# Attention row sums taken from the value product, small loads on two queues, and expert weighting shared between two engines in the last batch

## The chip, the core and the metric

One core of one Trainium2 chip runs the kernel. Its engines work side by side, each through its own list of instructions in order, and wait for each other with semaphores: TensorE (PE; its weight loads are listed apart as PEld), VectorE (DVE), ScalarE (ACT), GpSimd (POOL) and SyncE (SP), which here only starts DMA transfers. ScalarE starts transfers too. The metric is the device time of one execution in microseconds.

## What is computed

Eight samples of 1024 image tokens and 77 text tokens, 64 channels each, go through three layers. All arithmetic is float32.

```python
def _L0_tok_ref(...):                  # image tokens only
    q = x @ Wq + bq; k = x @ Wk + bk; v = x @ Wv + bv
    scores = jnp.einsum('btd,bsd->bts', q, k)
    retained = jnp.einsum('bts,bsd->btd', d_gamma_batched * scores, v)
    y = retained @ Wo + bo
    return jnp.where(y >= 0, y, prelu_a * y)
...
h = jnp.concatenate([h, txt], axis=1)
h = h + _L0_attn_ref(_layernorm(h), ...)   # softmax((x Wq^T)(x Wk^T)^T / 8) @ x
h = h + _L0_ffn_ref(_layernorm(h), ...)
# ffn: rmsnorm, causal attention (4 heads, 2 key heads, rope), rmsnorm,
# router: top 2 of 8 experts, out += weight_e * ((silu(f @ w1_e.T) * (f @ w3_e.T)) @ w2_e.T)
```

What matters below: the values of the second layer are the layer-normed rows `x` themselves, so their 64 channels sum to zero; and every expert's hidden rows are multiplied by a router weight for each token.

## The kernel before

The work of one sample (a batch in the code) is cut into five sides. **x** is the first layer and the second one: `split`, `turn`, `project`, `mix` (16 steps of the gated product), `norm`, `maxima` and 27 `attend` steps. **u** is the third layer's first norm, projections and rope. **y** is the causal attention, **v** the output projection, second rmsnorm and router, **w** the experts: 33 tiles `u` (3 chunks of tokens by 11 groups of 128 hidden rows). A sixth side, **s**, sets up weights and gates once (`first_loads`, `first_sets`, `first_products`, `first_weights` and the `setup_...` functions).

The order in which the sides take turns is a string of numbers, `TURNS_OF_A_BATCH` (L1961): `u4 v1 w3` means four steps of u, one of v, three of w. The string is gone through ten times; `BEHIND` (L1971) says how many steps each side starts late. Every engine runs its part of each step in this one order. So the sides of about three samples are interleaved, with only x at the start and only y, v and w of the last sample at the end.

**Attend steps.** For each chunk of 384 tokens (the last has 334) nine tiles of keys are gone through: PE makes scores (L698, L699 through `both`), ACT takes their exponential into `ring_a` (L954), and PE multiplies in `xv` (L839), which leaves the 64 weighted channels in two halves on PSUM bank `XO`. The softmax's denominator is summed apart: for tiles 1 to 8, POOL adds the exponentials up in `sums` (L1298, 8 adds a chunk, 24 a batch). `turn_back` then turns the result with a product by `fold` (L817, three a chunk) and sums `sums` over its partitions with a product by a column of ones (L818, three a chunk); VectorE divides (L1131, L1136) and adds to H, which is H2 (L1141).

**Experts.** For a tile, PE makes two products (L698, L699), ACT takes the silu of the first (L1604), VectorE multiplies it by the second (L1840), POOL multiplies by the router's weights (L1951), which SP has fetched as rows spread over partitions (L1886), and PE multiplies by w2 (L1489), for up to four tiles at a time, two tiles after their own products. `e_hid` counts POOL's tiles.

**Start.** SP starts all small weight loads one after the other (L452), ACT the first four gate tiles (L502). PE and VectorE begin with `first_products` and `first_weights`, which wait for all 15 small loads of group `tok`; then come the turns, first four `gates` steps of s, then x. At the end of x of a batch SP waits for H2 and starts the next sample's loads (L1855, L1856), since they overwrite what x used.

Of the kernel before, what the change touches and what calls it, by code (L numbers as in the profile page):

```python
# [7 lines left out]
ALU = mybir.AluOpType  # L8
# [3 lines left out]
P = 128  # L12
# [3 lines left out]
NT = 9  # L16
# [4 lines left out]
NC3 = 3  # L21
# [15 lines left out]
def early_fusion_kernel(nc, x, txt, gamma, tWq, tbq, tWk, tbk, tWv, tbv, tWo, tbo, prelu_a, aWq, aWk,  # L37
# [3 lines left out]
    with ctx:  # L41
# [61 lines left out]
        ones = sb("ones", [P, 1])  # L103
# [29 lines left out]
        sums = first.take(P, 2, CW)  # L133
# [24 lines left out]
        xv = sb("xv", [P, NT, C])  # L158
# [71 lines left out]
        at_added = sem("at_added", 24)  # L230
# [66 lines left out]
        e_hid = sem("e_hid", 33)  # L297
        e_part = sem("e_part", 33)
# [58 lines left out]
        def added(n):  # L357

            return (NT - 1) * (n // NT) + max(n % NT, 1)

# [53 lines left out]
        p_tok = sem("p_tok")  # L414
        p_in = sem("p_in")
# [17 lines left out]
        COUNT = {"tok": 0, "in": 0, "set": 0, "chain": 0}  # L433
# [13 lines left out]
        def first_loads(sp):  # L447
# [15 lines left out]
            load(stage[0:C, 2, 0:C], tWv, "tok")  # L463
            load(stage[0:C, 2, C:P], tWo, "tok")
            load(attn_f[:, 0:C], aWq, "tok")
            load(attn_f[:, C:P], aWk, "tok")
            load(bv_c[:, :], col(tbv), "tok")
            load(bo_row[:, :], row(tbo).broadcast_to([P, C]), "tok")
            load(a_c[:, :], prelu_a.broadcast_to([P, 1]), "tok")
# [30 lines left out]

        def load_gate(act, t):
            act.dma_start(gate_rows[t % 4], gamma[t * P:(t + 1) * P, :]).then_inc(p_g[t % 4], 16)  # L502
# [5 lines left out]
        def first_sets(pool):  # L508
# [8 lines left out]
            put(ones[:, :], 1.0)  # L517
# [8 lines left out]
        def first_products(pe, banks):  # L526
            pe.wait_ge(p_id, 16)
            pe.wait_ge(p_tok, 16 * COUNT["tok"])
            banks.fill(0, p_dv, 2)
            pe.transpose(PS[0:C, 0, 0:C], stage[0:C, 2, 0:C], ident[0:C, 0:C]).then_inc(p_pe, 1)  # L530
            pe.wait_ge(p_dv, 2)
            banks.fill(1, p_dv, 3)

            pe.matmul(PS[:, 1, 0:C], tok_f[:, 0:P], stage[0:C, 2, C:P], start=True, stop=True)
            pe.matmul(PS[:, 1, C:P], tok_f[:, P:2 * P], attn_f[:, C:P], start=True, stop=True)
            pe.matmul(PS[:, 1, P:P + C], tok_f[:, 256:384], stage[0:C, 2, C:P], start=True, stop=True).then_inc(p_pe, 1)

        def link(dve, ins):
            COUNT["chain"] += 1
            ins.then_inc(p_ch, 1)  # L540
            dve.wait_ge(p_ch, COUNT["chain"])

        def parts(dve, w, cs, src):
# [1557 lines left out]
```

## Time and profile before

| | us |
|---|---|
| median of 3 runs (lowest to highest) | 1406.84 (1406.66 to 1409.05) |
| the profiled execution, its own time | 1409.9 |
| its span, first to last instruction | 1407.2 |
| PE busy in the span | 1289.3 (92%) |
| DVE busy | 988.6 (70%) |
| POOL busy | 802.9 (57%) |
| ACT busy | 724.6 (51%) |

The profiled execution lies 3.06 us above the median, and 2.7 us of it lie outside the span. Busy time of PE counts a stretch in which matmuls are under way, so it is an upper value for the work. The page's chain of work that ended last gives PE 56% of the span, POOL 18%, DVE 9%.

### The profile page before, as it was taken

To read this page: it belongs to the slowest core of one execution; us is meant where nothing else is said; L and a number is where in the kernel's file an instruction comes from. 1 tells how busy PE (TensorE), PEld (TensorE's weight loads), DVE (VectorE), ACT (ScalarE), POOL (GpSimd) and SP (SyncE) were. 2 spreads that over 40 slices of the span, in tenths; PEclk is the share of its full clock that TensorE was granted. 3 is DMA by queue.
4 is the path that set the end of the run, shared out by engine and by line. 5 is a ranking of instruction groups with operands and counts; after the bars stand their busy time and mean duration, and the time that the engine had idled before them with its cause. 6 is when DMAs were issued, how large, how long until landed. Compare 5 with 4: busy or idle time off the path is not lost.

```text
span 1407.2 us, 23482 instructions
## 1 busy us (share of the span) xinstructions
PE 1289.3 (92%) x8155; PEld 931.9 (66%) x8155; DVE 988.6 (70%) x2103; ACT 724.6 (51%) x1456; POOL 802.9 (57%) x816
## 2 busy tenths in 40 slices
PE   4686899899998999999999999999998999989876
PEld 4464667686776757676766867677676866667554
DVE  2444957896769856897759866798577967699253
ACT  3333365554655465553655456554654646652742
POOL 1634345875287653866277652866458652873245
PEclk9888999999999999999999999999999999999999
DMA  6000000320013100230003200131003200121022
GB/s 176 21 1 8 1 1 1 102 68 21 1 40 95 48 9 1 75 91 17 9 10 107 66 9 1 47 107 29 9 2 91 78 22 2 36 90 49 9 94 87
DMA packets 65389, 60.85 MB, mean 43 GB/s; under 512 B 30457, under 2 KB 64185, under 8 KB 65273
## 3 DMA queue, kind: packets, MB, share of 16 engines
q1 hardware_dynamic: 64120, 55.17, 13.6%
q10 hardware_dynamic: 1152, 4.19, 0.8%
q8 instruction: 65, 1.06, 0.3%
q14 instruction: 52, 0.42, 0.1%
HBM read 56.79 MB, written 2.55 MB: 42 GB/s over the span
## 4 chain that ended last, share of the span: by engine, by line
PE 56%; POOL 18%; DVE 9%; issue 8%; ACT 6%; DMA 2%; SPq 1%; POOLq 0%; ACTq 0%; DVEq 0%
PE PS L698 12%; PE PS L699 10%; POOL region L1298 9%; PE PS L1348 6%; PE PS L1489 5%; POOL ring_y L1951 5%; PE PS L1402 5%; PE PS L1386 5%; PE PS L759 4%; PE PS L693 3%; DVE nmp_y L1638 2%; ACT ring_y L1539 2%; POOL st_u L1269 1%; PE PS L839 1%; DMA ring_y<-w_rows 1%
## 5 line engine op out<-in xcount | busy, mean ns | idle before, releaser
L1951 POOL TENSOR_TENSOR ring_y<-ring_y 128x384 f32<-128x384 f32 (+3 forms) x264 | 275.2, 1060 | 143.2 <-DVE ring_y L1840 116.2
L1539 ACT ACTIVATE ring_y<-PS 128x668 f32<-128x668 f32 (+5 forms) x288 | 182.2, 665 | 92.6 <-PE PS L1386 90.7
L1282 POOL TENSOR_TENSOR ring<-ring,gT 128x512 f32<-128x512 f32 x128 | 163.9, 1302 | 88.3 <-ACT ring L914 88.3
L1604 ACT ACTIVATE ring_y<-PS 128x384 f32<-128x384 f32 (+3 forms) x264 | 123.0, 478 | 175.8 <-PE PS L699 167.5
L698 PE MATMUL PS<-fT,w_s 128*128 128x384 f32 (+2 forms) x528 | 186.4, 354 | 0.4 <-DVE nmp_y L1638 0.2
L1638 DVE TENSOR_REDUCE nmp_y<-PS 128x2 f32<-128x736 f32 (+4 forms) x176 | 167.2, 993 | 27.7 <-PE PS L1348 26.1
L1298 POOL TENSOR_TENSOR region<-region,ring 128x384 f32<-128x384 f32 (+2 forms) x168 | 168.0, 1000 | 22.2 <-POOL region L1298 0.9
L699 PE MATMUL PS<-fT,w_s 128*128 128x384 f32 (+2 forms) x528 | 175.7, 334 | 0.0
L1840 DVE TENSOR_TENSOR ring_y<-PS,ring_y 128x384 f32<-128x384 f32 (+3 forms) x264 | 137.4, 533 | 44.9 <-ACT ring_y L1604 41.1
L1348 PE MATMUL PS<-kT,qT 128*128 128x368 f32 (+5 forms) x480 | 140.3, 379 | 4.6 <-DVE region L1065 1.8
L1489 PE MATMUL PS<-ring_y,w_s 128*64 128x384 f32 (+2 forms) x528 | 109.3, 504 | 33.4 <-POOL ring_y L1951 33.4
L698 PE MATMUL PS<-qa,ka 128*128 128x384 f32 (+2 forms) x344 | 136.1, 396 | 3.6 <-ACT qb L943 2.6
L1386 PE MATMUL PS<-qT,kT 128*128 128x334 f32 (+2 forms) x576 | 132.6, 332 | 1.2 <-ACT qT L1515 0.7
L954 ACT ACTIVATE ring<-PS 128x384 f32<-128x384 f32 (+3 forms) x216 | 91.1, 477 | 78.7 <-PE PS L699 77.2
L698 PEld LDWEIGHTS PS<-fT,w_s 128*128 128x128 f32 (+1 forms) x528 | 99.6, 189 | 38.6 <-issue 30.9
L914 ACT ACTIVATE ring<-PS 128x512 f32<-128x512 f32 x128 | 74.5, 601 | 95.9 <-PE PS L759 55.0
L1386 PEld LDWEIGHTS PS<-qT,kT 128*128 128x128 f32 x576 | 91.7, 189 | 38.7 <-issue 15.1
L1348 PEld LDWEIGHTS PS<-kT,qT 128*128 128x128 f32 x480 | 85.0, 188 | 37.9 <-DVE nmp_y L1638 16.5
L1111 DVE TENSOR_REDUCE nmp<-PS 128x1 f32<-128x367 f32 x216 | 101.5, 532 | 11.9 <-PE PS L699 10.9
L1919 POOL TENSOR_SCALAR_AFFINE_SELECT ring_y<-ring_y 128x512 f32<-128x512 f32 (+1 forms) x72 | 52.3, 727 | 100.6 <-ACT ring_y L1539 100.1
L1402 PE MATMUL PS<-ring_y,vv 128*32 128x334 f32 (+5 forms) x1152 | 101.4, 423 | 8.5 <-POOL ring_y L1919 4.2
L699 PEld LDWEIGHTS PS<-fT,w_s 128*128 128x128 f32 (+1 forms) x528 | 100.0, 189 | 1.3
(241 smaller groups left out, 2704.8 us busy)
## 6 DMA issues: line engine op xcount, KB each, us to landing
ring_y<-w_rows SPq DMA_DIRECT2D x48, 192.0 KB
ring_y<-w_rows SPq DMA_DIRECT2D x24, 167.0 KB
ring_y<-w_rows SPq DMA_DIRECT2D x16, 189.0 KB
ring_y<-w_rows SPq DMA_DIRECT2D x16, 186.0 KB
ring_y<-w_rows SPq DMA_DIRECT2D x16, 135.0 KB
ring_y<-w_rows SPq DMA_DIRECT2D x16, 132.0 KB
ring_y<-w_rows SPq DMA_DIRECT2D x16, 129.0 KB
qp<-in_L_tok_d_gamma_batched ACTq DMA_DIRECT2D x4, 512.0 KB, 4.3
```

The lines of the kernel that those rows point to most:

```text
L698: pe.matmul(o, lhs[0], rhs[0], start=True, stop=False)
L699: return pe.matmul(o, lhs[1], rhs[1], start=False, stop=True)
L1282: pool.tensor_tensor(ring[:, n % 6, :], ring[:, n % 6, :], gT[:, n % NTI, half(n // NTI)], ALU.mult)\
L1298: pool.tensor_tensor(total, ring_a[0:key, (n - 1) % 8, 0:wide] if jt == 1 else total, ring_a[0:key, n % 8, 0:wide], ALU.add).then_inc(at_a ...
L1348: m = pe.matmul(PS[:, k, 0:wide], qT[:, p, tile(t)], kT[:, g, wide * j:wide * j + wide], start=True, stop=not last)
L1386: m = pe.matmul(PS[:, k, o:WIDTH[c]], kT[:, g, tile(jt)], qT[:, p, c * CW + o:c * CW + WIDTH[c]], start=True, stop=True)
L1402: pe.matmul(PS[32 * n:32 * n + 32, YO, keep:WIDTH[c]], vv[0:key, jt, n // 2, :], ring_y[0:key, 4 * (v // 2 % 3) + n, keep:WIDTH[c]], start ...
L1489: pe.matmul(PS[C * h:C * h + C, YO, 0:WIDTH[c]], w2_s[0:GW[i], i, :], hid[0:GW[i], (NG * c + i) % HIDS, 0:WIDTH[c]], start=(i == h), stop= ...
L1539: act.activation(heads_of(u // 2)[0:key, :, p, keep:WIDTH[c]], PS[0:key, k:k + 2, keep:WIDTH[c]], ACT.Exp, scale=HD ** -0.5).then_inc(bx_e ...
L1638: dve.tensor_reduce(dst, PS[:, k:k + 2, 0:(wide if t else P)], AX.X, ALU.max, negate=True)\
L1840: dve.tensor_tensor(ring_y[0:gw, u % 4, 0:wide], PS[0:gw, k, 0:wide], ring_y[0:gw, u % 4, 0:wide], ALU.mult)\
L1951: pool.tensor_tensor(hid[0:gw, u % HIDS, 0:wide], ring_y[0:gw, u % 4, 0:wide], hid[0:gw, u % HIDS, 0:wide], ALU.mult)\
```

## The change

Four things change.

1. `xv` gets a 65th column of ones, set once by POOL in the setup. The value product takes columns 1 to 64, so its last output row is the softmax's denominator, and channel 0 is dropped. `turn_back` multiplies by `fold_a`, which has 65 columns: its column 0 gives minus the sum of channels 1 to 63, columns 1 to 63 the channels, and column 64 the denominator. POOL's adds, the products by `ones`, `sums`, and the waits on `at_added` are gone.
2. Seven of the 15 small loads go to ACT's queue, ahead of the gates, with a semaphore of their own (`p_tok_a`). `first_products` and `first_weights` stand after the x turns of the first batch instead of ahead of everything; VectorE's part there gets four small instructions for `fold_a`.
3. In the last batch VectorE weights the odd expert tiles, each after the product of the next even tile, and POOL the even ones.
4. `TURNS_OF_A_BATCH` and `BEHIND` are other numbers.

```diff
-                    pe.matmul(PS[:, k, 66 * t:66 * t + C], oT[:, tile(3 * c + t)], fold[:, :], start=True, stop=True)
-                    m = pe.matmul(PS[:, k, 66 * t + C:66 * t + C + 1], sums[:, c % 2, tile(t)], ones[:, :],
+                    m = pe.matmul(PS[:, k, 66 * t:66 * t + C + 1], oT[:, tile(3 * c + t)], fold_a[:, :],
                                   start=True, stop=True)
...
-                            pe.matmul(PS[C * h:C * h + C, XO, 0:WIDTH[c]], xv[0:key, i, :],
+                            pe.matmul(PS[C * h:C * h + C, XO, 0:WIDTH[c]], xv[0:key, i, 1:C + 1],
...
-                        act.wait_ge(at_added, upto(at_added, added(n - 8)))
...
-                        pool.tensor_tensor(total, ring_a[0:key, (n - 1) % 8, 0:wide] if jt == 1 else total,
-                                           ring_a[0:key, n % 8, 0:wide], ALU.add).then_inc(at_added, 1)
...
+            for h in range(2):
+                hs = slice(C * h, C * h + C)
+                dve.tensor_copy(fold_a[hs, 1:C + 1], ident[hs, hs])
+                dve.tensor_scalar(fold_a[hs, 0:1], ident[hs, C * h + C - 1:C * h + C], -1.0, None, ALU.add)
...
+                    pool.wait_ge(p_dv, 3)
+                    pool.memset(xv[:, :, C:C + 1], 1.0).then_inc(p_slots, 1)
...
+        def small_loads(act):
+            for dst, src in ((stage[0:C, 2, 0:C], tWv), (attn_f[:, 0:C], aWq), (bv_c[:, :], tbv.rearrange("(n a) -> n a", a=1)),
+                             (stage[0:C, 2, C:P], tWo), (attn_f[:, C:P], aWk),
+                             (bo_row[:, :], tbo.rearrange("(a n) -> a n", a=1).broadcast_to([P, C])),
+                             (a_c[:, :], prelu_a.broadcast_to([P, 1]))):
+                act.dma_start(dst, src).then_inc(p_tok_a, 16)
...
             if b == 0:
+                first_products(pe, banks)
                 pe.wait_ge(p_dv, 3)
...
+                        if b < B - 1:
+                            pe.wait_ge(e_hid, upto(e_hid, v + 1))
+                        else:
+                            pe.wait_ge(e_hid, upto(e_hid, v // 2 + 1))
+                            pe.wait_ge(e_hid_v, (v + 1) // 2)
...
+                    if b == B - 1 and u % 2 == 0 and u:
...
+                        v, gv = u - 1, GW[(u - 1) % NG]
...
+                        dve.tensor_tensor(hid[0:gv, v % HIDS, 0:wide], ring_y[0:gv, v % 4, 0:wide],
+                                          hid[0:gv, v % HIDS, 0:wide], ALU.mult).then_inc(e_hid_v, 1)
...
-            "u4 v1 w3 x1 u8 v1 u1 v1 u1 w1 v2 u2 v1 w2 x1 u1 w1 u1 w1 x1 v1 x1 u2 y2 u1 y1 u1 x1 u1 x1 w1 u1 "
+            "v1 u1 v1 u1 v1 u3 w2 v1 u3 x1 w3 u1 x1 u1 v1 u3 v1 u1 v1 u4 w1 x2 u2 w1 v1 w1 x1 v2 x1 u2 v1 u2 "
...
-        BEHIND = {"x": 0, "u": 37, "y": 77, "v": 79, "w": 66}
+        BEHIND = {"x": 0, "u": 53, "y": 77, "v": 91, "w": 74}
```

Line numbers shift with the change: L817 with L818 becomes L829, L839 becomes L850, L698 and L699 become L710 and L711, L1840 becomes L1842, and VectorE's weighting is L1850.

PE's first instructions, before (`hi_lo_u` and `xv` hold staged weights, L587 turns gate tiles, L719 is the x turn):

```order
L530 MATMUL PS<-ident,hi_lo_u 64x64
L534 MATMUL PS<-hi_lo_u,xv 128x64
L535 MATMUL PS<-xv 128x64
L536 MATMUL PS<-hi_lo_u,xv 128x64
L587 MATMUL PS<-ident,qp 128x128 x16
L719 MATMUL PS<-ident,hi_lo 128x128 x8
L698 MATMUL PS<-xb,tk_s 128x512
```

The same place of the changed kernel:

```order
L596 MATMUL PS<-ident,qp 128x128 x16
L731 MATMUL PS<-ident,hi_lo 128x128 x8
L529 MATMUL PS<-ident,hi_lo_u 64x64
L534 MATMUL PS<-hi_lo_u,xv 128x64
L535 MATMUL PS<-xv 128x64
L536 MATMUL PS<-hi_lo_u,xv 128x64
L710 MATMUL PS<-xb,tk_s 128x512
```

The gate tiles and the x turn now stand ahead of the four small products.

PE in the attend steps of the first batch, around the turn back of a chunk, before:

```order
L839 MATMUL PS<-ring,xv 64x384 x4
L817 MATMUL PS<-fold,region 128x64
L818 MATMUL PS<-ones,region 128x1
L817 MATMUL PS<-fold,region 128x64
L818 MATMUL PS<-ones,region 128x1
L817 MATMUL PS<-fold,region 128x64
L818 MATMUL PS<-ones,region 128x1
L698 MATMUL PS<-qa,ka 128x384
```

And in the changed kernel:

```order
L850 MATMUL PS<-ring,xv 64x384 x4
L829 MATMUL PS<-fold_a,region 128x65 x3
L710 MATMUL PS<-qa,ka 128x384
```

Three of six products are left, in the same place between the value product and the next scores.

VectorE in the last batch's experts, before (L1840 is the product of silu and second projection; the other rows are the router's):

```order
L1840 TENSOR_TENSOR ring_y<-PS,ring_y 128x384
L1797 TENSOR_TENSOR pair_y<-pair_y 128x192
L1800 TENSOR_REDUCE wt<-pair_y 128x24
L1840 TENSOR_TENSOR ring_y<-PS,ring_y 128x384 x3
L1803 SCALAR_TENSOR_TENSOR wt<-wt,pr 128x24
```

And in the changed kernel:

```order
L1842 TENSOR_TENSOR ring_y<-PS,ring_y 128x384
L1850 TENSOR_TENSOR ring_y<-ring_y 128x384
L1799 TENSOR_TENSOR pair_y<-pair_y 128x192
L1802 TENSOR_REDUCE wt<-pair_y 128x24
L1842 TENSOR_TENSOR ring_y<-PS,ring_y 128x384 x2
L1850 TENSOR_TENSOR ring_y<-ring_y 128x384
L1832 TENSOR_TENSOR hn_y<-PS,H2y 128x192
L1805 SCALAR_TENSOR_TENSOR wt<-wt,pr 128x24
```

The weightings (L1850) stand between the products and the router's steps.

## Rows read from the trace of the kernel before

**Rows 1.** Windows: busy time (instructions) of each engine, clock, DMA share, GB/s, by stage.
```profile
0.00:222.69 222.69, 168.46 (x983) 123.80 (x983) 123.51 (x278) 88.06 (x171) 89.38 (x96) 0.92 0.12 33
222.69:1194.93 972.24, 940.84 (x6039) 682.26 (x6038) 736.44 (x1542) 535.32 (x1080) 601.82 (x601) 0.99 0.15 42
```

**Rows 2.** Waits of PE (us, times, longest): 222.69 to 1194.93, then 1275 to the end.
```profile
PE PS L1489 <- POOL ring_y L1951: 18.1, 12, 2.6
...
PE PS L1489 <- POOL ring_y L1951: 12.5, 9, 2.9
```

**Rows 3.** Timeline 0 to 26: start, us, engine, line, operation, [idle before <-releaser].
```profile
0.80 0.87 ACTq L502 DMA_DIRECT2D qp<-in_L_tok_d_gamma_batched  x2
...
5.96 0.60 SPq L452 DMA_DIRECT2D bq_c<-in_L_tok_bq  x1
...
11.11 0.43 SPq L452 DMA_DIRECT2D a_c<-in_L_tok_prelu_a  x1
...
14.94 0.28 PE L530 MATMUL PS<-ident,hi_lo_u 64*64 64x64 f32 x1 [14.94 <-DMA a_c<-in_L_tok_prelu_a]
...
18.49 0.21 DVE L566 COPY bv_row<-PS 128x64 f32<-128x64 f32 x1
...
18.85 2.54 PE L587 MATMUL PS<-ident,qp 128*128 128x128 f32 x12 [0.60 <-DVE bv_row L566]
...
23.32 1.09 PE L719 MATMUL PS<-ident,hi_lo 128*128 128x128 f32 x8 [1.93 <-DVE hi_lo L1046]
...
24.75 0.77 PE L698 MATMUL PS<-xb,tk_s 128*128 128x512 f32 x1 [0.34 <-ACT xb L894]
```

**Rows 4.** DMA issues of the page: KB each, median us from issue to landing.
```profile
qp<-in_L_tok_d_gamma_batched ACTq DMA_DIRECT2D x4, 512.0 KB, 4.3
...
region<-in_L_tok_d_gamma_batched ACTq DMA_DIRECT2D x2, 512.0 KB, 7.7
```

**Rows 5.** Timeline: the first batch's last attend steps.
```profile
115.43 0.55 DVE L1175 TENSOR_REDUCE st_u<-region 128x6 f32<-128x384 f32 x1
...
119.33 0.21 POOL L1267 TENSOR_SCALAR st_u<-st_u 128x6 f32<-128x6 f32 x1
119.34 0.41 PE L817 MATMUL PS<-fold,region 128*128 128x64 f32 x2 [3.98 <-issue]
...
124.12 0.37 SPq L1855 DMA_DIRECT2D region<-in_x  x1
```

**Rows 6.** Timeline of PE in a later batch; each matmul is two records.
```profile
565.24 0.33 PE L818 MATMUL PS<-ones,region 128*128 128x1 f32 x2
565.44 0.41 PE L817 MATMUL PS<-fold,region 128*128 128x64 f32 x2
```

**Rows 7.** Line L818 in the whole span, then L1298 in the page's list of groups.
```profile
L818 PE MATMUL PS<-ones,region x144: 222/250/352, 102.2 to 1234.9; 128*128 128x1 f32 x144
...
L1298 POOL TENSOR_TENSOR region<-region,ring 128x384 f32<-128x384 f32 (+2 forms) x168 | 168.0, 1000 | 22.2 <-POOL region L1298 0.9
```

**Rows 8.** Timeline of POOL, PE and SP in a later batch, where its experts begin.
```profile
577.77 4.22 SPq L1886 DMA_DIRECT2D ring_y<-w_rows  x6
...
577.88 4.29 POOL L1298 TENSOR_TENSOR region<-region,ring 128x334 f32<-128x334 f32 x4
...
589.32 1.51 PE L1489 MATMUL PS<-ring_y,w_s 128*64 128x384 f32 x8 [1.91 <-POOL ring_y L1951]
...
589.69 0.40 SPq L1855 DMA_DIRECT2D region<-in_x  x1
```

**Rows 9.** Timeline of the last batch's experts, VectorE and POOL.
```profile
1362.16 0.36 DVE L1794 TENSOR_TENSOR pair_y<-pair_y,tri 128x192 f32<-128x192 f32 x1
...
1367.59 1.96 POOL L1951 TENSOR_TENSOR ring_y<-ring_y 80x384 f32<-80x384 f32 x2 [1.35 <-DVE ring_y L1840]
...
1368.13 1.64 DVE L1797 TENSOR_TENSOR pair_y<-pair_y 128x192 f32<-128x192 f32 x1
```

**Rows 10.** The chain that ended last, a transfer in its last part: start, us.
```profile
1352.73 10.40 DMA ring_y<-w_rows
```

## What the change was predicted to do

> **What bounds the kernel now.** I read the busy time by stage first [rows 1]. The two rows are a start and a middle; a third part, the end, is read from PE's waits. From 222.69 to 1194.93 six batches pass at 162.0 us each (972.24 / 6), and PE is busy in 940.84 of these 972.24 us: PE is the bound, with 31.4 us idle, 5.2 a batch. Ahead of that, in the first 222.69 us, PE is busy in 168.46 only, so 54.2 us are idle: the first sample runs alone through a chain of dependent steps. At the end the last sample runs out alone. So a microsecond taken off PE's list counts in the middle almost in full; off the middle, only what shortens the chain counts. The list of PE's waits comes next [rows 2]: in the six batches 18.1 of the 31.4 idle us end with POOL's weighting of an expert tile (L1951) ahead of the w2 product (L1489); from 1275 to the end it is 12.5. Then the timeline at the three places that the change touches [rows 3, 5, 8, 9].
>
> **Part 1, products by ones.** They are 72 (144 records of two each, 9 a batch) [rows 7]. From the start of one to the start of what follows takes 565.44 - 565.24 = 0.20 us [rows 6], although it has one column. 72 x 0.20 = 14.4 us of PE's list go. Column 65 of the product that stays adds one column to 64, and the value product keeps its shape; both at nothing, since they run on the same instructions as before. Only the 9 of the first batch lie where PE has gaps, so the bounds are 63 x 0.20 = 12.6 and 14.4. I take 14.2.
>
> **Part 1, POOL's adds.** 24 a batch of about 1.0 us (the page's row has 168 of the 192, at 1000 ns) [rows 7]: 24 us of POOL's 100.3 a batch (601.82 / 6) [rows 1] go. POOL is no bound there, so what counts is who waits behind an add. In the first batch it is plain [rows 5]: PE stands 3.98 us until the last add is done, and POOL starts the u norm's root at 119.33 though VectorE's sum for it (0.55 us from 115.43) was ready at 115.98, 3.35 us earlier. The next sample's load, which waits for H2, goes out at 124.12; with the sums in the product, H2 has only the three turns and VectorE's three steps behind the last value product, so I put it near 118, some 6.1 us earlier, and the new order gives x of the second batch its place earlier (9 turns after the first x ends instead of 16). The gain there is between 3.35 and 6.1; I take the middle, 4.7, and 9 as the far end, if the second sample fills more of the gaps. In the later batches the adds end just ahead of the experts: the last one at 582.17 (577.88 + 4.29), and the first w2 product stands 1.91 us up to 589.32 [rows 8]. In the 7 us between, POOL has norm roots and the weightings themselves. So of the 18.1 us in the middle, between nothing and all goes. I take a little over half, 10, because POOL then comes to the experts with nothing queued, and the new order has the first two expert tiles ahead of the norm's root on POOL instead of one.
>
> **Part 2, the start.** PE starts at 14.94, when the last of SP's small loads has landed; it was issued at 11.11 [rows 3]. The small products and VectorE's weights then take 3.8 us, to 18.70 (18.49 + 0.21), the gate turns end at 21.39 (18.85 + 2.54), the x turn at 24.41 (23.32 + 1.09), and the first projection starts at 24.75. Now ACT issues seven small loads first, at some 0.6 us each as on SP (0.60 for one of them), so the two gate tiles that took 0.87 from 0.80 on go out between 5.0 and 5.9, the second near 5.5; with 4.3 us to land [rows 4] PE has both at 9.8. The 16 turns take about 3.4 us (12 in 2.54), to 13.2, and the x turn ends 3.0 us later as now (24.41 - 21.39), at 16.2. Behind it stand the small products and weights, 3.8 us as now, 0.8 for four new instructions on `fold_a` (nearest row: VectorE's 0.21 at 18.49) and 0.3 to the projection: 21.1 instead of 24.75, a gain of 3.6. If the gates land as late as the slowest did, 7.7 us [rows 4], it is 24.5 and the gain 0.2; if the products run under the copies of the x turn, 5. The text's load, which x waits for too, now has eight small loads ahead of it on SP instead of 15; it lands near 11, under the gate turns, so it costs nothing.
>
> **Part 3, the last batch.** POOL's weighting takes about 1.0 us, 1.96 for two [rows 9]. On VectorE the same tile is a product of two operands in SBUF; a step on SBUF data of that size (128x384) takes 0.55 [rows 5]. So 16 tiles would save 0.45 each, at nine groups that PE waits for, at best 4 us of its 12.5 [rows 2]. Against it: while POOL works, VectorE's step on SBUF data at 1368.13 took 1.64 us, until POOL had finished its two (1367.59 + 1.96 = 1369.55), where one of the same size took 0.36 at 1362.16 with POOL idle [rows 9]. An odd tile is weighted right after the next even tile's product, which is when POOL starts on that even tile, so the two meet. If VectorE is held for the 1.0, a group that ends on an odd tile (tiles 3, 7, 21, 25, 29) is ready 0.55 + 1.0 + 0.55 = 2.1 us after its product instead of 1.0 to 1.1; 5 x 1.1 = 5.5, with the router's steps held on the same engine some 7 us lost, which alone would make 1381. I take 0 between a gain of 4 and a loss of 7, as POOL also loses its backlog. The Trainium skill, page GPSIMD Engine Reference, section 1 Specifications, says that GpSimd shares its SBUF interfaces with VectorE and contends with VectorE instructions that have two SBUF inputs; that speaks against this part, and the 1.64 us row agrees with it. By that rule the loss of 7 would stand in place of the 0.
>
> **Part 4, the order.** It is priced above where it meets a wait. One more place: the next sample's `split` on ACT, which waits for its load, stands 18 turns and three expert tiles after the end of x, where 35 turns and ten tiles were. I cost it at nothing: three tiles, a w2 group of 1.51 [rows 8] and the router's projection are some 4.4 us of PE work, about what a load takes (11.11 to 14.94 is 3.8 us [rows 3]).
>
> **Sum.** 14.2 + 4.7 + 10 + 3.6 + 0 = 32.5 us. The profiled execution took 1409.9, so 1377.4; the median of the runs shown is 3.06 lower, at 1406.84, which gives 1374.
>
> **Rivals.** *The waits on POOL stay and VectorE is held at the end.* POOL's lateness is then due to the roots and the weightings, not to the adds (for it: the adds are over 7 us before the product that stands [rows 8]; against it: POOL's list loses a quarter). 1374 + 10 + 7 = 1391. *The order fills more gaps.* All of the 18.1, 9 at the first batch, and 4 at the end: 1374 - 8.1 - 4.3 - 4 = 1358 (for it: 54.2 idle us at the start and an order made anew; against it: most of those gaps are a chain in one sample). *The next sample's load is late, and the result is slower than before.* It goes out on the queue behind the router rows, and one such transfer took 10.40 us at the end [rows 10]. With 4.4 us of cover ACT would stand 6 us at `split`, with silus and exponentials queued behind it and PE waiting for their banks; in seven batches 42 us: 1374 + 42 = 1416. It decides from 32.5 / 7 = 4.6 us a batch, a load that lands 9 us after H2. Against it: SP's row loads before it end at 581.99 (577.77 + 4.22) and the load goes out at 589.69 [rows 8], so its queue had 7.7 us to run empty. *A part doesn't do what it says*: ACT's seven loads might delay the gates as much as the weights were late; then the start gives nothing and the time is 1378, inside the forecast.
>
> **How the numbers follow.** Forecast, 1362 to 1387: 0.66. POOL waits stay, 1391: 0.15. More gaps filled, 1358: 0.11. Late load, 1416: 0.05. Gains that cancel, within 0.2% (1404 to 1409.7, about what a measurement of this kernel can tell from no change): 0.03. The range 1356 to 1394 takes in the forecast and the first two rivals with a few us of their own spread and leaves out the last two and the far sides of the first two, somewhat under 0.2. Faster by over 0.2%: 0.92, within: 0.03, slower: 0.05.
>
> **What would show it.** In the profile after: the first projection near 21; no stand of PE ahead of the first batch's last turn back, and the second sample's load near 114 (118 less the 3.6); PE busy less by some 14 us in all; a period near 158.6 (162.0 less 1.8 for nine products and 1.6 for POOL); the row of L1489 waiting for POOL at half or less; VectorE's weightings at 0.55 or near 1.6. It is wrong if the period stays above 160, or if ACT is seen waiting for x's load at `split`.

## The result: a third of the forecast

The changed kernel takes 1395.82 us (median of 4 runs, 1394.5 to 1398.24), the kernel before 1407.94 beside it. The ratio is 0.9916, with a 95% interval of 0.99 to 0.9932: some 12 us faster, outside the forecast's range and little over a third of its 32.5. The span of the profiled execution fell from 1407.2 to 1396.2.

**Where the 11 us are.** First the busy time by stage, cut at the loads of the third and of the eighth sample, so that five whole periods lie in the middle. Columns as in [rows 1]: the stretch, its length, busy us of PE, PEld, VectorE, ACT and POOL with instructions, granted clock. The kernel before, then the kernel after:

```profile
0.00:265.99 265.99, 209.08 (x1255) 152.52 (x1257) 151.96 (x339) 114.97 (x229) 126.33 (x135) 0.94 0.12 34
265.99:1076.39 810.40, 783.90 (x5032) 568.78 (x5030) 613.82 (x1286) 446.14 (x900) 501.51 (x501) 0.99 0.15 42
1076.39:1407.20 330.81, 296.34 (x1873) 210.61 (x1869) 222.79 (x480) 163.50 (x327) 175.10 (x182) 0.98 0.18 54
```

```profile
0.00:259.70 259.70, 209.38 (x1208) 151.83 (x1209) 144.38 (x333) 112.19 (x224) 74.01 (x83) 0.92 0.11 33
259.70:1058.58 798.88, 773.31 (x4942) 556.81 (x4941) 592.96 (x1286) 449.50 (x900) 371.80 (x381) 1.00 0.15 42
1058.58:1396.20 337.62, 300.77 (x1865) 211.54 (x1863) 231.62 (x506) 167.84 (x332) 138.95 (x146) 0.97 0.18 54
```

The period fell from 162.1 to 159.8 us (798.88 / 5), not to 158.6. The first stretch gained 6.3, the five periods 11.5, and the last stretch lost 6.8; since the new order puts these loads at another place among the rest, the two ends are to be read together, and together they lost 0.5. PE's idle time in the middle hardly moved: 26.5 us before (810.40 - 783.90), 25.6 now. So almost all of the 11.5 us is PE's busy time (10.6), in which the products by ones are missing and the granted clock is 1.00 for 0.99. In the whole span PE is busy 5.9 us less (1289.32 to 1283.46), not 14.

PE's waits in the same five periods (us in total, times, longest), before and after:

```profile
PE PS L1489 <- POOL ring_y L1951: 17.3, 11, 2.6
```

```profile
PE PS L1486 <- POOL ring_y L1961: 9.7, 5, 1.9
PE PS L1395 <- POOL ring_y L1929: 4.0, 5, 0.8
PE PS L705 <- DVE hi_lo_u L1223: 2.9, 3, 1.0
PE PS L1341 <- DVE nm L1640: 2.3, 5, 0.5
```

The wait for POOL's weighting did fall, by 7.6 us, near what was priced [rows 2]. Behind it stand smaller waits for POOL's masks, for the u norm and for the maxima, so that the sum of idle time is almost the old one.

**The start**, answering to [rows 3 and 4] (timeline: start, duration, engine, line, what, idle time before and its releaser):

```profile
5.09 1.17 ACTq L501 DMA_DIRECT2D qp<-in_L_tok_d_gamma_batched  x2
...
11.53 3.65 PE L596 MATMUL PS<-ident,qp 128*128 128x128 f32 x16 [11.53 <-DMA qp<-in_L_tok_d_gamma_batched]
...
17.11 1.97 PE L731 MATMUL PS<-ident,hi_lo 128*128 128x128 f32 x8 [1.93 <-DVE hi_lo L1056]
...
23.18 0.79 PE L710 MATMUL PS<-xb,tk_s 128*128 128x512 f32 x1 [1.88 <-DVE bv_row L575]
```

The gate turns start at 11.53, not at 9.8, the x turn takes 1.97 instead of 1.09, and PE, after its small products, stands 1.88 until VectorE has the last of the weights. The first projection comes at 23.18, 1.6 us earlier than before and 2 later than forecast.

**The first batch's end**, answering to [rows 5]: the stand of 3.98 us for POOL is gone, and the second sample's load goes out at 115.55 instead of 124.12. What follows it is a stand of 6.22 for VectorE.

```profile
113.63 0.88 PE L829 MATMUL PS<-fold_a,region 128*128 128x65 f32 x6 [0.58 <-ACT region L969]
120.73 1.54 PE L705 MATMUL PS<-ident,hi_lo_u 128*128 128x128 f32 x6 [6.22 <-DVE hi_lo_u L1223]
```

**The last batch**, answering to [rows 9 and 10]:

```profile
1348.60 0.99 POOL L1961 TENSOR_TENSOR ring_y<-ring_y 128x384 f32<-128x384 f32 x1 [3.88 <-DMA ring_y<-w_rows]
...
1351.05 0.56 DVE L1850 TENSOR_TENSOR ring_y<-ring_y 128x384 f32<-128x384 f32 x1 [2.39 <-DMA ring_y<-w_rows]
...
1351.75 1.55 PE L1486 MATMUL PS<-ring_y,w_s 128*64 128x384 f32 x4 [3.25 <-DVE ring_y L1850]
```

Both engines stand until router rows have landed, and PE's longest stand (3.25 us) follows from that. VectorE's 16 weightings take 0.49 to 0.71 us each, and where POOL starts a tile while VectorE is at one, it is POOL that takes longer, 1.24 us here for some 1.0 alone:

```profile
L1850 DVE TENSOR_TENSOR ring_y<-ring_y x16: 494/545/709, 1341.4 to 1388.4; 128x384 f32<-128x384 f32 x10, 128x334 f32<-128x334 f32 x5, 80x384 f32<-80x384 f32 x1
...
1362.57 0.55 DVE L1850 TENSOR_TENSOR ring_y<-ring_y 128x384 f32<-128x384 f32 x1
...
1362.73 1.24 POOL L1961 TENSOR_TENSOR ring_y<-ring_y 128x384 f32<-128x384 f32 x1 [1.61 <-DVE ring_y L1842]
```

### The profile page after: what moved, and what is told of

It is laid out like the page before. It is cut to its first block, busy times and chain, and to the rows that moved or that the text cites. A ratio compares the mean times of both kernels' runs of the same rounds, so it can differ in the third digit from the quotient of the medians.

```text
span 1396.2 us, 22811 instructions
## 1 busy us (share of the span) xinstructions
PE 1283.5 (92%) x8011; PEld 920.2 (66%) x8011; DVE 968.9 (69%) x2123; ACT 729.5 (52%) x1456; POOL 584.8 (42%) x608
## 3 DMA queue, kind: packets, MB, share of 16 engines
q1 hardware_dynamic: 63432, 55.07, 13.7%
## 4 chain that ended last, share of the span: by engine, by line
PE 69%; DVE 13%; issue 7%; POOL 5%; ACT 3%; DMA 2%; SPq 1%; ACTq 0%; POOLq 0%; DVEq 0%
PE PS L710 14%; PE PS L711 12%; PE PS L1395 6%; PE PS L1486 6%; PE PS L1379 6%; PE PS L1341 5%; PE PS L705 5%; PE PS L850 4%; PE PS L772 4%; DVE nmp_y L1640 4%; POOL ring_y L1961 2%; DMA ring_y<-w_rows 2%; POOL st_u L1281 1%; DVE ring_y L1842 1%; PE PS L781 1%
## 5 line engine op out<-in xcount | busy, mean ns | idle before, releaser
L1961 POOL TENSOR_TENSOR ring_y<-ring_y 128x384 f32<-128x384 f32 (+3 forms) x248 | 256.8, 1046 | 223.5 <-DVE ring_y L1842 148.0
L710 PE MATMUL PS<-fT,w_s 128*128 128x384 f32 (+2 forms) x528 | 188.0, 357 | 1.1 <-DVE nm L1640 0.4
L711 PE MATMUL PS<-fT,w_s 128*128 128x384 f32 (+2 forms) x528 | 175.7, 334 | 0.0
L1842 DVE TENSOR_TENSOR ring_y<-PS,ring_y 128x384 f32<-128x384 f32 (+3 forms) x264 | 137.2, 530 | 37.4 <-ACT ring_y L1606 34.7
L1341 PE MATMUL PS<-kT,qT 128*128 128x368 f32 (+5 forms) x480 | 147.1, 386 | 11.8 <-DVE nm L1640 6.3
L710 PE MATMUL PS<-qa,ka 128*128 128x384 f32 (+2 forms) x344 | 132.3, 386 | 1.2 <-ACT qb L954 0.6
L1486 PE MATMUL PS<-ring_y,w_s 128*64 128x384 f32 (+2 forms) x528 | 108.4, 501 | 26.5 <-POOL ring_y L1961 19.0
L1929 POOL TENSOR_SCALAR_AFFINE_SELECT ring_y<-ring_y 128x512 f32<-128x512 f32 (+1 forms) x72 | 48.0, 667 | 167.3 <-ACT ring_y L1536 167.0
L710 PEld LDWEIGHTS PS<-fT,w_s 128*128 128x128 f32 (+1 forms) x528 | 99.5, 189 | 27.0 <-issue 18.9
L1379 PEld LDWEIGHTS PS<-qT,kT 128*128 128x128 f32 x576 | 91.0, 190 | 35.4 <-ACT ring_y L1536 12.8
L964 ACT ACTIVATE ring<-PS 128x384 f32<-128x384 f32 (+3 forms) x216 | 87.5, 478 | 40.6 <-PE PS L711 38.8
L1279 POOL TENSOR_SCALAR sty<-sty 128x6 f32<-128x6 f32 (+1 forms) x16 | 3.8, 235 | 230.8 <-DVE sty L1745 230.8
L711 PEld LDWEIGHTS PS<-fT,w_s 128*128 128x128 f32 (+1 forms) x528 | 99.7, 189 | 0.7
```

Source lines behind the costliest of these rows:

```text
L710: pe.matmul(o, lhs[0], rhs[0], start=True, stop=False)
L711: return pe.matmul(o, lhs[1], rhs[1], start=False, stop=True)
L1341: m = pe.matmul(PS[:, k, 0:wide], qT[:, p, tile(t)], kT[:, g, wide * j:wide * j + wide], start=True, stop=not last)
L1379: m = pe.matmul(PS[:, k, o:WIDTH[c]], kT[:, g, tile(jt)], qT[:, p, c * CW + o:c * CW + WIDTH[c]], start=True, stop=True)
L1486: pe.matmul(PS[C * h:C * h + C, YO, 0:WIDTH[c]], w2_s[0:GW[i], i, :], hid[0:GW[i], (NG * c + i) % HIDS, 0:WIDTH[c]], start=(i == h), stop= ...
L1842: dve.tensor_tensor(ring_y[0:gw, u % 4, 0:wide], PS[0:gw, k, 0:wide], ring_y[0:gw, u % 4, 0:wide], ALU.mult)\
```

## Experiments

Ratios are to the kernel before on the same chip, where its median lies between 1407.94 and 1411.91 us, so runs are best compared by their ratios; 0.001 is 1.4 us. "Part 1" to "part 4" are those of the prediction.

| run | parts in it | median us | ratio [interval] |
|---|---|---|---|
| kernel after | 1, 2, 3, 4 | 1395.82 | 0.9916 [0.99, 0.9932] |
| e_sums_only | 1 | 1393.87 | 0.9873 [0.9849, 0.9896] |
| e_order_only | 4 | 1455.06 | 1.0309 [1.0285, 1.0332] |
| e_old_order | 1, 2, 3 | 1393.9 | 0.9875 [0.9851, 0.9899] |
| e_pool_tail | 1, 2, 4 | 1397.76 | 0.9901 [0.9878, 0.9923] |
| e_old_start | 1, 3, 4 | 1397.43 | 0.99 [0.9884, 0.9915] |
| e_pe_half | PE's half of 1 | 1418.88 | 1.0046 [1.0028, 1.0064] |
| e_pool_half | POOL's half of 1 | 1399.36 | 0.9918 [0.9901, 0.9935] |
| e_odd | 1, two tiles a batch on VectorE | 1391.0 | 0.9858 [0.9841, 0.9874] |
| e_gates_first | 1, 2 with the gates first | 1391.01 | 0.9849 [0.9833, 0.9866] |
| e_start2 | 1, another start | 1381.3 | 0.9789 [0.977, 0.9808] |
| e_start2_new_order | 1, 4, that start | 1389.61 | 0.9843 [0.983, 0.9857] |
| e_best | 1, that start, two tiles on VectorE | 1383.48 | 0.9807 [0.9793, 0.9821] |

### Which part does it

My first theory (A) was that the new order gives back at the two ends what the rest gains; the rival (B), that the order makes most of the gain.

**The sums alone.** Part 1 on the kernel before:

```diff
-                    pe.matmul(PS[:, k, 66 * t:66 * t + C], oT[:, tile(3 * c + t)], fold[:, :], start=True, stop=True)
-                    m = pe.matmul(PS[:, k, 66 * t + C:66 * t + C + 1], sums[:, c % 2, tile(t)], ones[:, :],
+                    m = pe.matmul(PS[:, k, 66 * t:66 * t + C + 1], oT[:, tile(3 * c + t)], fold_a[:, :],
...
-                        pool.tensor_tensor(total, ring_a[0:key, (n - 1) % 8, 0:wide] if jt == 1 else total,
-                                           ring_a[0:key, n % 8, 0:wide], ALU.add).then_inc(at_added, 1)
```

> Part 1 alone: column of ones and the 65-column fold, no products by ones, no adds on POOL; the old order, start and tail. Theory A (the order gives back at the two ends what it gains: between the first and the second batch's u norm the kernel after loses 3.4 us of its lead, and 4.5 more behind the last y): the sums alone give most of the 12 us and more, 1388 to 1393. Theory B (the sums are small, 0.03 to 0.08 us of real PE time per product, and the order makes most of the gain): 1399 to 1404.

1393.87, ratio 0.9873. The bands were written for a kernel before at 1407.94; by the ratio the run stands at 1390, in theory A's band. One part of four gives at least what all four do.

**The order alone.** Only `TURNS_OF_A_BATCH` and `BEHIND` are the new ones:

```diff
-        BEHIND = {"x": 0, "u": 37, "y": 77, "v": 79, "w": 66}
+        BEHIND = {"x": 0, "u": 53, "y": 77, "v": 91, "w": 74}
```

> Part 4 alone: the kernel before with the new table of turns and the new offsets, nothing else. Theory A: no gain or a loss, 1408 to 1416, because the adds and products by ones are still there and fill and drain are longer. Theory B: 1398 to 1403.

1455.06, 3.1% slower, far outside both. PE's waits in five of its periods begin with one at the last turn back, 4 us each, as in the first batch of the kernel before [rows 5], where "issue" also hid POOL's last add:

```profile
PE PS L817 <- issue: 20.2, 5, 4.2
```

Those stands are not the whole loss: in the five periods PE is idle for 37.3 us (26.5 before) and busy for 799.2 (783.9), at a granted clock of 0.97 (0.99). My reading, which no further run tests, is that the new order brings the turn back close behind the value products and so needs the adds gone. In any case it is a partner of part 1 and cannot be priced on the old kernel; whether it gains on the new one needs the next run.

**The kernel after, old order:**

> The kernel after with the old table of turns and offsets (part 4 undone). Theory A: faster than the kernel after by what fill and drain lost, less the POOL waits that come back (18.1 us in six batches instead of 11.6): 1386 to 1392. Theory B: slower than it, 1398 to 1404.

1393.9, ratio 0.9875, against 0.9916 with the new order. The intervals only just part, but the sign is A's and B is out. It takes as long as the sums alone, so parts 2 and 3 add nothing that these times show.

**POOL weights all tiles of the last batch** (part 3 undone):

> The kernel after with POOL weighting all tiles of the last batch (part 3 undone). By the forecast (nothing either way) 1395.8 within 1. In the trace of the kernel after POOL and VectorE both stand until router rows land in the last batch (3.9 and 2.4 us): if that transfer is the limit, the engine that weights does not matter, 1395 to 1397. If VectorE's weighting saves its 0.45 us at the nine groups, 1400; if it is held by POOL, 1389.

0.9901 against 0.9916, overlapping: no difference, as forecast. That fits the rows above, where the longest stand comes from late router rows and not from the engine that weights.

**Part 2 undone:**

> The kernel after with part 2 undone (all small loads on SP, first products and weights ahead of everything). On the old order part 2 brought the first projection 1.9 earlier and kept that to the end: so 2 slower than the kernel after, near 1398; by the forecast 3.6 slower, 1399.5.

0.99 against 0.9916, overlapping: the predicted 3.6 us are not there. In the trace the first projection is at 24.39 instead of 23.18, and the spans are 1397.2 and 1396.2: 1 us.

### The two halves of the sums

PE's half keeps POOL's adds and the waits for them, and replaces the products by ones; POOL's half drops the adds and keeps the 72 products. As diffs on the sums alone, PE's half and then POOL's:

```diff
+                pe.wait_ge(at_added, upto(at_added, added(NT * (c + 1) - 1)))
...
+                        pool.tensor_tensor(total, ring_a[0:key, (n - 1) % 8, 0:wide] if jt == 1 else total,
+                                           ring_a[0:key, n % 8, 0:wide], ALU.add).then_inc(at_added, 1)
```

```diff
+                    m = pe.matmul(PS[:, k, 66 * t + C + 1:66 * t + C + 2], oT[:, tile(3 * c + t)], ones[:, :],
+                                  start=True, stop=True)
```

> PE's half of part 1 on the kernel before: the column of ones and the 65-column fold replace the 72 products by ones, but POOL still adds up its sums (nobody reads them) and PE and ACT still wait for them; old order, start and tail. Theory A (the middle's gain is the products' PE time and nothing of POOL's: with the sums alone 45 products took 11.2 us of PE busy time off five batches, 0.25 each, and PE's idle time did not fall): 72 x 0.2 to 0.25, so 14 to 18 us faster than before, POOL's waits as before (17.3 us in five batches), and PE still stands 4.0 us at the first batch's last turn back. Rival (the adds hold PE back once it has less to do): 2 to 6 us faster only, and the wait for POOL grows.

> POOL's half of part 1 on the kernel before: no adds and no wait for them, the sums come from the 65th column, but 72 products by ones stay (of the same 128 x 128 weights and one column, their result unread); old order, start and tail. The prediction's terms: 4.7 at the first batch and 10 of POOL's waits, 14.7 us faster than before. Theory A: only the stand at the first batch's last turn back, 3 to 5 us faster, and in the middle one wait for another: POOL's 17.3 us in five batches fall, VectorE's hi_lo_u rises, the period stays near 162.

What these two expectations call theory A, that the middle's gain is the products' PE time, fell. Its rival for PE's half foresaw that the wait for POOL grows (17.3 to 25.6 us), but not a loss. PE's half is 0.46% **slower** than before; POOL's half alone is 0.8% faster, and both together 1.3%. Five periods of each, first the window, then PE's waits. PE's half:

```profile
265.67:1079.62 813.95, 778.52 (x4942) 561.22 (x4940) 608.32 (x1286) 445.61 (x900) 503.98 (x501) 0.98 0.14 42
```

```profile
PE PS L1506 <- POOL ring_y L1968: 25.6, 11, 3.6
```

POOL's half:

```profile
262.05:1064.20 802.15, 777.98 (x5031) 564.07 (x5031) 584.85 (x1286) 445.94 (x900) 378.22 (x381) 1.00 0.15 42
```

```profile
PE PS L1483 <- POOL ring_y L1945: 10.1, 10, 1.2
PE PS L707 <- DVE hi_lo_u L1224: 5.8, 5, 1.2
```

Both, the sums alone:

```profile
260.86:1061.72 800.86, 772.72 (x4945) 558.28 (x4942) 582.85 (x1286) 445.99 (x900) 378.99 (x381) 0.99 0.14 42
```

```profile
PE PS L1479 <- POOL ring_y L1941: 12.3, 10, 1.8
PE PS L705 <- DVE hi_lo_u L1220: 7.8, 4, 2.2
```

Read down: 45 products by ones cost PE 5.3 us of busy time (777.98 to 772.72, and 783.90 to 778.52 with the adds), 0.12 each. That is what was left of their time, and not what they take: in these five periods the granted clock stood at the lower of its two levels for 14 us before, 24 in PE's half, none in POOL's half and 10 in the sums alone (from the traces' clock record). So each time the products went, some 10 us more ran at the lower level, which by estimate hides up to 5 us of work. And the period does not follow even the 5.3. With the adds, PE's idle time goes from 26.5 to 35.4 (813.95 - 778.52); without them, from 24.2 to 28.1, so that 1.3 us of the 5.3 arrive. The place is the end of the attention, where the experts begin. PE's half there, POOL and PE:

```profile
579.58 4.70 POOL L1315 TENSOR_TENSOR region<-region,ring 128x334 f32<-128x334 f32 x4
584.35 1.01 POOL L1968 TENSOR_TENSOR ring_y<-ring_y 128x384 f32<-128x384 f32 x1
...
585.73 1.33 POOL L1286 TENSOR_TENSOR st_u<-st_u,nhalf 128x6 f32<-128x6 f32 x1
587.14 3.90 POOL L1968 TENSOR_TENSOR ring_y<-ring_y 128x384 f32<-128x384 f32 x3
```

```profile
591.19 2.83 PE L1506 MATMUL PS<-ring_y,w_s 128*64 128x384 f32 x8 [3.53 <-POOL ring_y L1968]
```

POOL runs from the last adds through one weighting, the u norm's root and three weightings without a break longer than 0.1 us. This list ends when it ends; PE, with less to do, only stands longer in front of it (3.53 us; 1.91 in [rows 8]). And the stand is paid twice: the eight products behind it took 2.83 us instead of the 1.51 of [rows 8].

The clock also makes most of what POOL's half gains. Its five periods are 8.3 us shorter than before (810.40 - 802.15), of which only 2.3 are idle time: the wait for POOL fell from 17.3 to 10.1, but the wait for the u norm rose from 1.5 to 5.8. The other 5.9 are busy time (783.90 - 777.98) with the same products in it, at a clock that no longer falls.

How much each half is worth hangs on which is made first: POOL's half first gives 11.6 us and PE's then 6.3; PE's half first gives -6.5 and POOL's then 24.4 (1.0046 to 0.9873).

With the adds gone it is the u norm on VectorE that PE reaches too early. The sums alone, PE:

```profile
583.61 1.50 PE L705 MATMUL PS<-ident,hi_lo_u 128*128 128x128 f32 x6 [2.21 <-DVE hi_lo_u L1220]
...
585.49 0.41 PE L711 MATMUL PS<-qkv_s,hT 128*128 128x256 f32 x1
...
587.28 0.28 PE L710 MATMUL PS<-qkv_s,hT 128*128 128x256 f32 x1
```

**Two tiles a batch off POOL.** Is POOL's list what PE still pays for? In the sums alone VectorE weights tiles 1 and 3:

```diff
+        ODD = (1, 3)
...
-                    if u < NC3 * NG:
+                    if u < NC3 * NG and u not in ODD:
```

> Sums alone, with VectorE weighting tiles 1 and 3 in every batch, so that the first w2 group does not wait behind the u norm's root (1.3 us) on POOL. If POOL's list with that root in it is what PE pays for: the wait of the w2 product for POOL falls from 12.3 us in five batches to under 5, and the time from 1393.9 to 1385 to 1389. If what is freed is taken by the next wait (VectorE's hi_lo_u, 7.8 us in five batches, grows): 1392 to 1395. If VectorE is held by POOL while it weights: 1396 or more.

1391.0, ratio 0.9858 against 0.9873: between the two answers and not told apart from no gain. The waits show why (same five periods):

```profile
PE PS L1484 <- DVE ring_y L1845: 13.7, 6, 2.3
PE PS L1484 <- POOL ring_y L1956: 4.3, 5, 0.9
```

The wait for POOL fell to 4.3 as asked, and a wait for VectorE's weighting of 13.7 took its place.

### The start

**Gates first.** One change to part 2, on the old order with POOL's weighting:

```diff
-                small_loads(act)
                 for t in range(4):
                     load_gate(act, t)
+                    if t == 1:
+                        small_loads(act)
```

> The kernel after with the old order and POOL weighting all tiles, and one change to the start: ACT issues the first two gate tiles ahead of the seven small loads instead of behind them. In the other start (first projection 15.63) three things were changed; this is the first of them alone. Theory (the gates' late issue costs about half of it, the weights on VectorE behind the x step the rest): the gate turns begin near 6, the first projection at 18 to 19 instead of 22.3, and the time falls by about 4, to 1389 to 1391. Rival (the x step waits for the text's load, so the gates' issue is covered): first projection 21.5 to 22.3, 1393 to 1395.

My theory missed in its mechanism. The gate turns began at 5.58, but the first projection came at 21.76, as the rival had it:

```profile
14.28 0.63 ACT L898 ACTIVATE hi_lo<-region 128x512 fp32r<-128x512 f32 x1 [3.23 <-DMA H<-in_txt]
```

```profile
21.76 0.79 PE L709 MATMUL PS<-xb,tk_s 128*128 128x512 f32 x1 [1.88 <-DVE bv_row L574]
```

ACT stood until the text had landed, 7.3 us after SP issued it at 6.96, and VectorE's weights then followed behind its x step. The time, 1391.01, lies at the end of the theory's band, but its ratio, 0.9849, is not told apart from 0.9875, so it decides nothing.

**All three.** Gates first, the text right behind x on SP, and the small products and weights not behind the x step: VectorE makes the copies for the products before it and the two projections' weights right behind it.

```diff
             sp.dma_start(xin, x[0:1, :, :, :].rearrange("a o (t p) f -> p (a o t) f", p=P)).then_inc(x_in, 16)
+            sp.wait_ge(p_set, 2)
+            sp.dma_start(H[0:LAST, NTI, :], txt[0:1, :, :].rearrange("a t f -> (a t) f")).then_inc(x_in, 16)
...
+            if b == 0:
+                first_products(pe, banks)
             yield "split"
...
             if b == 0:
-                first_products(pe, banks)
-                pe.wait_ge(p_dv, 3)
+                pe.wait_ge(p_tk, 1)
...
+            if b == 0:
+                first_copies(dve)
             yield "split"
```

> Another start on the kernel after with the old order and POOL weighting all tiles: ACT issues the two gate tiles first, then the seven small loads; SP loads the text right behind x; PE makes the small products ahead of the x turn; VectorE makes the projection's weights right behind its x step and the rest later. Theory (part 2 missed because the gates were issued 4.3 us later, and because the weights stand on VectorE behind the x step that waits for gates and text): the first projection starts at 14 to 16 instead of 22.3, and as the 2 us of part 2 stayed to the end, so do these: 1384 to 1388. Rival (a later transfer, the w1 and w3 rows, holds the first batch): the gain is gone before the second sample's load, 1391 to 1394.

1381.3, ratio 0.9789: somewhat better than the theory's band, the fastest kernel of this case, and 1.3% below the kernel after in the ratios. The first projection starts at 15.63, as expected, 6.7 us ahead of the old order's run (22.29):

```profile
5.73 1.94 PE L603 MATMUL PS<-ident,qp 128*128 128x128 f32 x8 [5.73 <-DMA qp<-in_L_tok_d_gamma_batched]
...
11.57 0.31 PE L530 MATMUL PS<-ident,hi_lo_u 64*64 64x64 f32 x1 [1.64 <-DMA a_c<-in_L_tok_prelu_a]
...
13.78 1.97 PE L741 MATMUL PS<-ident,hi_lo 128*128 128x128 f32 x8
15.63 0.77 PE L718 MATMUL PS<-xb,tk_s 128*128 128x512 f32 x1
```

The ratio falls by more than that, 12.1 us (0.9875 to 0.9789). In the traces 6.8 of 12.3 us are there at the third sample's load (252.14 against 258.92), 2.3 come in the five periods and 3.2 behind them. The mean granted clock of these two executions is 0.978 against 0.971; what makes the part beyond the start is not shown.

**That start with the new order:**

> The faster start with the new table of turns and offsets (POOL weights all tiles). Same start and same products as the 1381.3 of the old order, so that only the order differs. If the new order costs at the fill and behind the last y: 1384 to 1388. If its shorter periods pay for that: 1379 to 1382.

0.9843 against 0.9789, intervals apart: the order costs 0.54%, 7.6 us, a little more than the first answer's band allows. The periods are alike (159.4 with the old order, 159.7 with the new). What differs lies ahead of them. The weights of the product that turns the results back, first and last start (the last two numbers before the shape), old order and new:

```profile
L1509 PEld LDWEIGHTS PS<-fold,pair_y x144: 187/192/338, 268.6 to 1375.3; 128*128 128x128 f32 x144
```

```profile
L1509 PEld LDWEIGHTS PS<-fold,pair_y x144: 186/192/338, 273.9 to 1383.0; 128*128 128x128 f32 x144
```

5.3 of the 7.7 us are lost before the first sample's results. There the new order has PE longer at the lower clock; two windows of the old order and of the new:

```profile
130.00:140.00 10.00, 6.50 (x43) 5.55 (x44) 9.62 (x23) 4.19 (x9) 3.76 (x3) 1.00 0.01 2
140.00:150.00 10.00, 9.18 (x48) 6.26 (x47) 9.81 (x13) 3.55 (x8) 3.89 (x4) 1.00 0.01 2
```

```profile
130.00:140.00 10.00, 7.15 (x27) 5.58 (x27) 8.61 (x17) 2.11 (x5) 5.74 (x5) 0.61 0.00 2
140.00:150.00 10.00, 9.05 (x35) 7.49 (x35) 6.96 (x9) 3.14 (x6) 2.62 (x3) 0.70 0.00 0
```

That is 62 records of PE in those 20 us instead of 91, at about the same busy time. The old order has its slow windows a little earlier: from 110 to 130 its clock reads 0.66 and 0.83, the new order's 0.57 and 1.00. Worked out from the six windows from 100 to 160, the lower level holds for some 10 us in the old order and 24 in the new. That this stretch is slower is shown; that the clock is the whole of the 5.3 us is not, since the two orders do not do the same work there. The other 2.4 us are spread over the later batches, and their cause stays open.

**The gaining parts together:**

> The parts that gained, put together: sums in the products, old order, the faster start, POOL weighting all tiles but 1 and 3 of every batch, which VectorE weights. If the gains add (2.9 of the two tiles by their run, 12.6 of the start): 1377 to 1380. If VectorE has no room for them once the start is shorter: 1381 to 1383.

1383.48, 0.9807 against 0.9789 without the two tiles, intervals overlapping: the gains do not add, and no run shows the two tiles to be a gain.

## Why the prediction was wrong

It took PE's list as the bound of the middle, so that "a microsecond taken off PE's list counts in the middle almost in full", and it added the products and the adds up as if each had its own idle time to give back. By the ratios, with 1410 us to 1, and with the adds taken out first:

| term | forecast | measured |
|---|---|---|
| products by ones | 14.2 | 6.3 without the adds (0.9918 to 0.9873), -6.5 with them |
| POOL's adds, first batch and middle | 4.7 + 10 | 11.6 [9.2 to 14.0] |
| the start | 3.6 | 1.6 at the first projection, none in the times |
| the last batch | 0 | 0, within the intervals |
| the order | 0 | -5.8 here, -7.6 with the other start |
| sum | 32.5 | 11.8 |

- **Products by ones: the step that failed.** Forecast 14.2 us, measured 6.3, and a loss of 6.5 with the adds in place. They took 0.19 us from start to start with the adds gone, as the row of 0.20 said [rows 6]; but this time was not PE's to give. Ahead of the experts POOL's list, and with the adds gone VectorE's u norm, end when they end, and PE's gain turned into idle time and, behind the longer stands, into a lower clock. Idle time of 5.2 us a batch is small, yet it stands at the waits to which PE comes early when the products are gone.
- **POOL's adds: near in size, in part by luck.** 14.7 forecast, 11.6 measured. The first batch came as reasoned: its next sample's load goes out 5.3 us earlier in POOL's half (118.81 for 124.12), inside 3.35 to 6.1. In the middle "a little over half" of the waits was to go, and the five periods did shrink by 8.3 us; but PE's idle time fell by 2.3 only, and 5.9 came through the clock, a path that the prediction does not have.
- **The start: mis-sized.** The first gate was there 6.4 us after its issue at 5.09; the prediction had 4.3 from 5.5 [rows 4], so the gate turns began 1.7 late. They and the x turn took 1.2 longer than forecast; in the old order's run, with the same start, the x turn took 1.10 again, so the start does not explain its 1.97. The small products and weights behind it took 4.1, some 0.8 less than forecast. In sum 2.1 late of the 3.6, and of the 1.6 that stayed at the first projection the times show none. The text, which the prediction had landing near 11, had landed at 14.2 in the run with the gates first, and ACT, with PE behind it, waited for it there; in the kernel after the later gates hid it.
- **The last batch: right in the sum and in neither of its ends.** VectorE saved nothing that the times show, with router rows landing late at the longest stand, and it was not held: 0.55 and not 1.6. Where the two met it started first, and POOL took 1.24 to 1.27 for some 1.0. By the rule cited in the prediction (the Trainium skill, GPSIMD Engine Reference, section 1 Specifications) there would have been a loss of 7, which did not come. The contention itself does show, here on POOL and below on VectorE.
- **The order: wrong.** "I cost it at nothing" looked at two or three places in the steady state, and there it is near nothing: periods of 159.8 with either order. It costs mostly at the fill, ahead of the first sample's results (5.3 of 7.7 us), where no term had been set.
- **The rivals.** That POOL's waits stay was half true: 17.3 us became 9.7, with other waits beside them. VectorE was not held. The late load of the next sample is there as a wait: ACT stands 14.0 us at `split` in seven batches for the text, which the prediction named as a sign that it is wrong. It has no price that shows: with the old order the wait is absent, and the period is 159.8 too. None of the rivals was the cause.

Of the signs that were named, three came (no stand at the first batch's last turn back, the second load at 115.55 for 114, weightings at 0.55), and four did not (the first projection, PE's busy time, the period, the POOL wait at half: 56%).

## What to carry to other kernels

An engine that is 97% busy is not the bound at every place: before a saving on it is counted, look for the waits behind the place where it falls, and ask whether the engine waited for has a list of its own that runs without a break up to the release. Add to a longer wait what it does to the granted clock behind it. Two halves of an edit can have opposite signs apart and a gain together, so price the half that frees the waited-for engine first. An order of work has a price at the fill that no steady period shows, and a chain at the start is worth its time: three moves there, on the old order, gained as much as the whole change.

## What the runs showed of the hardware

- **A stand of PE is paid a second time.** Behind stands of 2.21 to 3.53 us in these rows the granted clock fell to the lower of its two levels (1.2 GHz of 2.4; 0.51 of full speed from 591 to 594 in PE's half): products of 0.28 us took 0.41, and eight w2 products 2.83 instead of 1.51, in the rows above. The sums alone around the row at 583.61:

```profile
580.00:583.00 3.00, 1.40 (x8) 1.01 (x7) 3.00 (x7) 1.16 (x3) 2.66 (x3) 1.00 0.46 112
583.00:587.00 4.00, 3.36 (x15) 2.98 (x16) 2.88 (x9) 0.98 (x2) 2.90 (x3) 0.59 0.54 165
587.00:592.00 5.00, 5.00 (x29) 3.48 (x28) 4.10 (x13) 2.26 (x7) 2.02 (x3) 0.99 0.11 37
```

  So a wait listed at 2.21 us cost some 1.2 us more: six turns took 1.50 instead of the 1.01 that they take in POOL's half, and eight products were 0.21 apart instead of 0.12. That fits POOL's half, which with the products by ones left in has 5.9 us less of PE busy time than before in five periods (783.90 - 777.98): its longest stand there is 1.2 us, and its clock reads 1.00.

- **VectorE and POOL slow each other.** In the kernel after, a VectorE product of two operands in SBUF took 0.56 us with POOL idle (at 573.74), and another of the same size 1.18 just after POOL had started on two tiles, which took 2.30 for some 2.0:

```profile
573.74 0.56 DVE L1197 TENSOR_TENSOR region<-H,st_u 128x384 f32<-128x384 f32 x1
...
576.01 2.30 POOL L1961 TENSOR_TENSOR ring_y<-ring_y 128x384 f32<-128x384 f32 x2 [7.26 <-issue]
...
576.25 1.18 DVE L1184 TENSOR_TENSOR region<-region 128x384 f32<-128x384 f32 x1
```

  Here the trace agrees with the contention that the Trainium skill (GPSIMD Engine Reference, section 1 Specifications) names for VectorE instructions with two SBUF inputs. The slowed step belongs to the u norm, for which PE waits. In the rows of the last batch VectorE had started first and POOL was the slower one (1.24 at 1362.73): in these rows the step that started second paid more.

- **A second queue saved issue time, and the gates paid for it.** The small load `a_c` was issued at 4.62 instead of 11.11 and took 5.4 us to land instead of 3.7. A gate tile issued at 5.09, among small loads on two queues, was there after 6.4 us; issued first, at 0.81, after 4.9. The Trainium skill (Trainium Kernel Development and Optimization, section Key Constraints) says that the queues share the same 16 DMA engines and that issuing from several saves issue time only. The traces agree in that SP had issued its last small load at 6.8 us instead of 11.5, while single loads took longer; the small products, whose loads were in earlier, now stood behind the gates and the text.
